# Retention and shared expert placed between the expert tiles, expert rows scattered per token, plain fp32 gate and up projection

**Profile.** One profiled execution on the slowest core, in us unless ns is written; L12 is line 12 of the kernel. 1 busy time (PEld: TensorE's weight loads), 2 busy tenths in 40 slices (PEclk: granted clock), 3 DMA queues, 4 the chain that ended last, 5 costly groups with the idle time before them and its releaser, 6 DMA issues.

```text
span 342.7 us, 6243 instructions
## 1 busy us (share of the span) xinstructions
PE 301.7 (88%) x1528; PEld 227.1 (66%) x1528; DVE 222.6 (65%) x509; ACT 179.2 (52%) x467; POOL 165.0 (48%) x150
## 2 busy tenths in 40 slices
PE   8878778999999999999999999998873478857995
PEld 7635656777777777777777777743533378756894
DVE  4589358756665566556665788858943755927567
ACT  1675065777677767777677776654343122122110
POOL 1467367343334333343334430209888886787610
PEclk9999699999999999999999999999997576566556
DMA  6997129998988999999999993123122333232300
GB/s 199 382 348 264 33 66 349 358 297 292 296 250 281 300 300 288 293 303 296 304 293 291 320 347 99 48 69 116 49 71 68 92 94 88 83 105 77 93 16 31
DMA packets 35702, 68.09 MB, mean 199 GB/s; under 512 B 6203, under 2 KB 22919, under 8 KB 35664
## 3 DMA queue, kind: packets, MB, share of 16 engines
q1 hardware_dynamic: 29856, 52.35, 46.3%
q0 software_dynamic: 5824, 15.48, 14.7%
HBM read 59.61 MB, written 12.32 MB: 210 GB/s over the span
## 4 chain that ended last, share of the span: by engine, by line
PE 62%; DVE 12%; POOL 11%; issue 10%; DMA 3%; ACT 0%; SPq 0%; POOLq 0%; DVEq 0%
PE ps L1204 21%; PE ps L1233 12%; PE ps L1232 8%; POOL w_split L451 6%; PE ps L1214 4%; PE ps L1190 4%; DVE aT L1055 3%; PE ps L1302 3%; POOL early_w L451 3%; PE ps L1316 2%; DVE one_hots L768 2%; DMA digits<-table,gcol 2%; PE ps L1348 2%; DMA x_slab<-in_x 1%; POOL sact_lo L517 1%
## 5 line engine op out<-in xcount | busy, mean ns | idle before, releaser
L442 POOL DMA_INDIRECT digits<-table,gcol x66 | 69.6, 1054 | 111.0 <-DVE gcol L938 102.9
L1204 PE MATMUL ps<-w_split,xT_both 128*128 128x352 f32 x396 | 81.7, 341 | 1.4 <-ACT xT_both L581 1.4
L1204 PEld LDWEIGHTS ps<-w_split,xT_both 128*128 128x128 f32 x396 | 62.1, 188 | 23.3 <-issue 23.0
L813 DVE SCALAR_TENSOR_TENSOR act<-ps,digits,sg 128x176 f32<-128x176 f32 x64 | 25.6, 400 | 54.5 <-ACT sg L587 51.6
L821 DVE TENSOR_TENSOR w_split<-w_ring,w_split 128x704 fp32r<-128x704 f32 x66 | 58.4, 884 | 1.5 <-ACT w_split L575 0.5
L575 ACT CAST w_split<-w_ring 128x704 fp32r<-128x704 f32 x66 | 51.8, 784 | 0.0
L600 ACT COPY y<-ps 128x256 f32<-128x256 f32 x66 | 24.6, 373 | 43.4 <-PE ps L1233 42.7
L1233 PE MATMUL ps<-w_slab,aT 48*128 48x256 f32 x132 | 45.9, 428 | 0.0
L675 ACT ACTIVATE qbd_hi<-x_slab,k 128x128 fp32r<-128x128 f32 x64 | 20.5, 390 | 47.7 <-PE ps L1316 47.7
L451 POOL DMA_INDIRECT w_split<-routed,key_idx x36 | 38.6, 1071 | 12.8 <-issue 9.8
L1232 PE MATMUL ps<-w_ring,aT 128*128 128x256 f32 x132 | 39.7, 382 | 0.0
(11 more groups left out here) (172 smaller groups left out, 477.6 us busy)
## 6 DMA issues: line engine op xcount, KB each, us to landing
w_ring<-in_w SPq DMA_DIRECT2D x66, 480.0 KB, 4.1
routed<-y SPq DMA_DIRECT2D x66, 128.0 KB
w_slab<-in_w SPq DMA_DIRECT2D x66, 48.0 KB, 4.7
digits<-table,gcol POOLq DMA_INDIRECT x66, 4.8
x_slab<-in_x SPq DMA_DIRECT2D x4, 256.0 KB, 3.4
table<-tab_slab POOLq DMA_DIRECT2D x1, 1024.0 KB, 8.4
resid<-in_x SPq DMA_DIRECT2D x1, 1024.0 KB, 8.6
tab_slab<-resid SPq DMA_DIRECT2D x2, 512.0 KB, 4.4
```

The source lines that it names most:

```text
L442: pool.indirect_dma_start(out=rows[:, r, :], out_offset=None, in_=table, in_offset=bass.IndirectOffsetOnAxis(ap=gcol[:, r:r + 1], axis=0), ...
L1204: ins = mm(ps[2 + k % 2][:, 0:2 * F], rr(a[:, k % 2, h * P:(h + 1) * P]), rr(b[:, k % (2 if b is w_lo else 4), h * 2 * F:(h + 1) * 2 * F]) ...
```

**Timings so far.**

| what | value |
|---|---|
| time, median of 3 runs | 344.91 us (343.03 to 345.27) |
| span of the profiled execution | 342.7 us |
| TensorE matmul busy | 301.7 us (88%) |
| VectorE busy | 222.6 us (65%) |
| ScalarE busy | 179.2 us (52%) |
| GpSimd busy | 165.0 us (48%) |
| data moved | 68.09 MB, mean 199 GB/s |

**Task.**

```python
xn = layernorm(x)
q, k, v = xn @ Wq + bq, xn @ Wk + bk, xn @ Wv + bv     # 8 heads of 32
# retention, per head with decay g:  out_i = sum_(j<=i) g^(i-j) (q_i . k_j) v_j
scores = softmax(xn @ gate_w.T)                        # 64 experts
w, ids = top_k(scores, 6);  w = w / sum(w)
routed = sum over the 6 experts e of w_e * (silu(xn @ Wg[e]) * (xn @ Wu[e])) @ Wd[e]   # inner width 176
shared = (silu(xn @ Sg) * (xn @ Su)) @ Sd              # inner width 352
out = x + retention(q, k, v) + routed + shared
```

**Modification.** The rolled loops become straight code of 65 tiles (one extra tile instead of two). Gate and up are two plain fp32 matmuls; the high and low halves are made no more. The down weights are split 96 and 80 rows. The shared expert (12 half blocks) and the retention of chunks 0 to 4 (five pieces each) are put between tiles: half blocks at tiles 2 to 13, pieces at every second tile from 14 to 62; chunks 5 to 7 follow the last tile. Scores are 8 matmuls of contraction 32 per chunk in plain fp32, with the decay folded into q and k, and the shared down projection is plain fp32. Each tile's rows are scattered by GpSimd to the place (token, which of its 6), so that each chunk's parts come back with one plain load; the table has 64 more columns with these places. The ring has 12 slots, and the rows of a token are added in halves on VectorE (6 chunks) and GpSimd (2 chunks).

```diff
-RING = 16
+RING = 12
+FIRST_LOADS = 6
...
-W1C = 2 * 2 * F + H
-RESID_ROWS = T + P
-Y_BUFS = 4
+W1C = 4 * F
+W2C = 2 * H
+AHEAD = 8
...
+PLAN = {}
+for _m in range(6):
+    PLAN[2 + 2 * _m] = (("shared_gate", _m),)
+    PLAN[3 + 2 * _m] = (("shared_up", _m),)
+LOOP_CHUNKS = 5
+for _c in range(LOOP_CHUNKS):
+    for _k, _p in enumerate(("keys", "scores", "shared_down", "values0", "values1")):
+        PLAN[14 + 10 * _c + 2 * _k] = ((_p, _c),)
+TAIL_CHUNKS = range(LOOP_CHUNKS, NC)
...
+    parts = nc.dram_tensor("parts", [T * TOPK, H], f32, kind="Internal").ap()
...
+            sp.wait_ge(sw_out, n_ov * 16 + 16)
+            for b in range(Y_BUFS):
+                sp.wait_ge(y_out[b], y_stored(b))
...
+                sp.dma_start(part_sb[:, c % PARTS, :], parts_v[:, c, :]).then_inc(parts_in[c % PARTS], 16)
...
+            def scatter(t):
+                b = t % Y_BUFS
+                pool.wait_ge(y_sb, t + 1)
+                pool.wait_ge(sidx_ready, t + 1)
+                pool.indirect_dma_start(
+                    out=parts, out_offset=bass.IndirectOffsetOnAxis(ap=sidx[:, t:t + 1], axis=0),
+                    in_=y[:, b, :], in_offset=None,
+                    bounds_check=T * TOPK - 1, oob_is_err=False).then_inc(y_out[b], 16)
...
+                    gather(t + AHEAD)
+                if t >= 2:
+                    scatter(t - 2)
...
-                nc.scalar.copy(rr(w_hi[:, k % 4, :]), w1_sb[:, k % RING, 0:4 * F]).then_inc(whi_sb, 1)
...
+                nc.scalar.copy(xT[:, t % 2, :], ps[XA][:, 0:H]).then_inc(xT_sb, 1)
...
-                V.tensor_tensor(rr(w_lo[:, k % 2, :]), w1_sb[:, k % RING, 0:4 * F], w_hi[:, k % 4, :],
-                                ALU.subtract).then_inc(wlo_sb, 1)
...
-                V.tensor_tensor(rr(xT_lo[:, k % 2, :]), ps[k % 2][:, 0:H], xT[:, k % 2, :], ALU.subtract)\
-                    .then_inc(xlo_sb, 1)
...
+            def mask_scores(c):
+                dve.wait_ge(s_ps, c + 1)
+                if c >= 1:
+                    dve.wait_ge(o_ps, c)
+                for h in range(HG):
+                    ins = V.tensor_tensor(pT[:, h, :].rearrange("p (g i) -> p g i", g=NG),
+                                          ps[D0 + h][:, 0:NG * P].rearrange("p (g i) -> p g i", g=NG),
+                                          c_32("causal").unsqueeze(1).to_broadcast([P, NG, P]), ALU.mult)
+                ins.then_inc(p_sb, 1)
+
...
+                part = part_sb[:, c % PARTS, :]
+                dve.wait_ge(parts_in[c % PARTS], 16 * (c // PARTS + 1))
+                link(V.tensor_tensor(part[:, 0:3 * H], part[:, 0:3 * H], part[:, 3 * H:6 * H], ALU.add))
+                link(V.tensor_tensor(part[:, 0:H], part[:, 0:H], part[:, H:2 * H], ALU.add))
+                link(V.tensor_tensor(part[:, 0:H], part[:, 0:H], part[:, 2 * H:3 * H], ALU.add))
+                dve.wait_ge(o_sb, c + 1)
+                V.tensor_tensor(x_sb[:, c, :], x_sb[:, c, :], part[:, 0:H], ALU.add).then_inc(res_sb, 1)
...
-            gather_parts(0)
...
-                for n, (a, b, ready) in enumerate(((xT, w_hi, None), (xT_lo, w_hi, xlo_sb), (xT, w_lo, wlo_sb))):
-                    if ready is not None:
-                        pe.wait_ge(ready, t + 1)
-                    for h in range(NG):
-                        ins = mm(ps[2 + k % 2][:, 0:2 * F], rr(a[:, k % 2, h * P:(h + 1) * P]),
-                                 rr(b[:, k % (2 if b is w_lo else 4), h * 2 * F:(h + 1) * 2 * F]),
-                                 start=(n == 0 and h == 0), stop=(n == 2 and h == NG - 1))
+                for h in range(NG):
+                    ins = mm(bank[:, 0:2 * F], xT[:, xb, h * P:(h + 1) * P], w1_sb[:, slot, h * 2 * F:(h + 1) * 2 * F],
+                             start=(h == 0), stop=(h == NG - 1))
...
+            def down(t, b, slot):
                 pe.wait_ge(aT_sb, t + 1)
-                mm(ps[6 + k % 2][:, 0:H], aT[:, k % 2, 0:P], w1_sb[:, slot, 4 * F:W1C], start=True, stop=False)
-                mm(ps[6 + k % 2][:, 0:H], aT[0:F2, k % 2, P:2 * P], w2_sb[0:F2, slot, :],
...
+            def shared_half(m, o, done):
+                n, f = m // 3, m % 3
+                w = fw_of(f)
+                at = o * FS + f * FSP
+                if m >= 2:
+                    pe.wait_ge(sact_sb, m - 1)
+                for k in range(NG):
+                    ins = mm(ps[D0 + 2 * (m % 2) + o][0:w, :], sgu_sb[:, k, at:at + w], xnT[:, k, n * 512:(n + 1) * 512],
+                             start=(k == 0), stop=(k == NG - 1))
+                ins.then_inc(done, 1)
+
...
+            def scores(c):
+                pe.wait_ge(kT_sb, c + 1)
+                pe.wait_ge(q_scaled, 2 * (c // 4) + 2)
+                if states_before(c + 1):
+                    pe.wait_ge(st_sb, states_before(c + 1))
+                if c >= 1:
+                    pe.wait_ge(o_sb, c)
+                else:
+                    pe.wait_ge(extra_ready, EXTRA)
+                for g in range(NG):
+                    for h in range(HG):
+                        part = slice(h * D, (h + 1) * D)
+                        ins = mm(ps[D0 + h][:, g * P:(g + 1) * P], kT[part, c % 2, g * P:(g + 1) * P],
+                                 qT[part, g, c * P:(c + 1) * P], start=True, stop=True)
+                ins.then_inc(s_ps, 1)
+
...
+            def shared_down(c):
+                pe.wait_ge(p_sb, c + 1)
+                pe.wait_ge(sact_sb, 3 * (c // 4) + 3)
+                for f in range(3):
+                    w = fw_of(f)
+                    mm(ps[D0][:, 0:H], sact[0:w, f, c * P:(c + 1) * P], sdn_sb[0:w, f, :], start=(f == 0), stop=False)
+
+            def values(c, g):
+                m = c % SEQ_CHUNKS
+                if m > 0:
+                    mm(ps[D0][:, g * P:(g + 1) * P], qT[:, g, c * P:(c + 1) * P],
+                       state[:, (m + 1) % 2, g * P:(g + 1) * P], start=False, stop=False)
+                for h in range(HG):
+                    at = g * P + h * D
+                    ins = mm(ps[D0][:, at:at + D], pT[:, h, g * P:(g + 1) * P], kv[:, c, H + at:H + at + D],
+                             start=False, stop=(h == HG - 1 and g == NG - 1))
+                if g == NG - 1:
+                    ins.then_inc(o_ps, 1)
+
...
+            for t in range(TILES):
+                if t + 1 < TILES:
+                    tile_gate_up(t + 1)
+                if t + 2 < TILES:
+                    tile_trans_x(t + 2)
+                if t >= 1:
+                    tile_down(t - 1)
...
-                        for n, (a, b) in enumerate(((sact_hi, sdn_hi), (sact_lo, sdn_hi), (sact_hi, sdn_lo))):
-                            mm(bank[:, 0:H], rr(a[0:fw, f, c * P:(c + 1) * P]), rr(b[0:fw, f, :]),
-                               start=(f == 0 and n == 0), stop=False)
...
```

More of the change, by code:

```diff
@@ L37 @@
 SKIP = 4096
-SUM_CHUNKS = 3
+WARM_UP = 14
+PACE = 3
+LOOP_PACE = 2
+LO_POOL = 3
+LISTED_AT = 12
+POOL_SUMS = (2, 4)
 C32 = {}
 _at = 0
-for _n, _w in (("ident", P), ("mask8", 8), ("padrow", 1), ("iota_e", E), ("slot_e", E), ("slot_x", E), ("iota_s", P), ("hmask", HG),
-               ("gc", NG), ("bdmask", P), ("kscale", H), ("qscale", NG * P), ("decay", HEADS * P)):
+for _n, _w in (("ident", P), ("mask8", 8), ("iota_e", E), ("iota_s", P), ("ones_before", NC), ("causal", P),
+               ("kscale", H), ("qscale", NG * P), ("bdg", H)):
     C32[_n] = (_at, _at + _w)
@@ L61, with states_before, fw_of @@
 C16W = _at
+PLAN = {}
[7 more added lines that the diff above has]
+TAIL_CHUNKS = range(LOOP_CHUNKS, NC)
+def states_before(c):
+    return sum(1 for n in range(c) if n % SEQ_CHUNKS < SEQ_CHUNKS - 1)
+def fw_of(f):
+    return min(FSP, FS - f * FSP)
 def build(nc, x, wq, wkv, bq, bkv, gate, sgu, sdn, w1, w2, c32, c16, out):
@@ L118, in build @@
         gate_sb = sb("gate_sb", [P, NG, E])
-        early_w = slab("early_w", 3 * NG * H)
-        wq_sb = view(early_w, 0, NG, H)
-        wkv_sb = view(early_w, NG * H, NG, 2 * H)
+        with nc.sbuf_tensor("early_w", [P, 3 * NG * H], f32) as early_w:
+            wq_sb = view(early_w, 0, NG, H)
+            wkv_sb = view(early_w, NG * H, NG, 2 * H)
+        xT = sb("xT", [P, 2, H])
+        slab("end_of_early_w", 2 * H)
+        aT = sb("aT", [P, 2, 2 * P])
         bq_sb = sb("bq_sb", [P, NG])
@@ L140, in build @@
         hi_h = view(digits, 2 * NE + NE // 2, NE, dt=f16)
[L141 to L146, removed]
+        rows = view(digits, 0, AHEAD, ROW)
         top8 = sb("top8", [P, NC, 8])
@@ L181, in build @@
             pass
[L183 to L190, removed]
+        w1_slab = slab("w1_ring", RING * W1C)
@@ L191, in build @@
+        w1_sb = view(w1_slab, 0, RING, W1C)
+        part_sb = view(w1_slab, 0, PARTS, TOPK * H)
+        with nc.sbuf_tensor("first_w2_slots", [P, FIRST_LOADS * W2C], f32), \
+                nc.sbuf_tensor("wkv_hi", [P, NG, 2 * H], f32) as wkv_hi, \
                 nc.sbuf_tensor("wkv_lo", [P, NG, 2 * H], f32) as wkv_lo:
             pass
```

(255 more changed lines are left out.)

775 lines of the change are left out of this document (183 added, 592 removed).

**Outcome.** Faster: a run takes 13.3% less time than it did.

| | before | after |
|---|---|---|
| time, median | 344.91 us | 298.49 us |
| span of the profiled execution | 342.7 us | 298.6 us |
| first gate and up | 48.84 us | 49.27 us |
| last tile ends | 228 us | 260 us |
| behind the tiles | 114 us | 38 us |

The ratio is 0.867, 95% interval 0.8627 to 0.8713: 46 us less. I had predicted 326 us, between 313 and 342. Some runs of a kernel fell in a slower state, about 2% longer; the ratio rests on the fast runs, the medians are of all.

The account below looks back on a forecast made before the run. TensorE was taken as the limit between first and last tile; 57 us prologue, 182 for 65 tiles, 21 + 36 for inserted work and 30 for the end gave 326 us, 80% between 313 and 342.

Parts of the forecast that it names:

- The direction: Whole kernel: faster by over 1% at chance 0.87, within 1% at 0.04, slower by over 1% at 0.09.
- Where the tiles begin: Ahead of the tiles: a prologue of 57 us, with the tile stretch of the kernel before starting at 56.86 us.
- A tile takes about 2.8: Tile loop: gate and up rise from 1.08 to about 1.3 us, down matmuls stay near 1.1; 65 x 2.8 = 182 us.
- My way to slower: Tiles: 352 column fp32 matmul costs 0.88, tile 3.3 us, pieces make TensorE wait; about 360 us; slower by over 1%: 0.09.
- Shared expert 21 us: Between tiles: shared gate and up add 21 us of TensorE time, 24 matmuls of 0.88 us.
- Five chunks at about 7: Retention between tiles: 36 us for five chunks; each has down matmuls 1.7, eight scores 2.4, state and values 3.
- Since TensorE has no room there it is added in full: Tile loop: work moved between tiles adds its whole TensorE time, 21 + 36 us.
- The end, 30 us: Behind the last tile: three last chunks chained through TensorE, ScalarE and VectorE, about 10 us each, loads and sums beside.

**Why the prediction was wrong.**

The direction held: work behind the last tile, where the clock was about 0.6 and TensorE waited for GpSimd and VectorE, was moved between the tiles, and the gathers went. The time fell by 46 us where I had 19, and lies under my range. These are the steps:

- **Where the tiles begin: misread.** I took the first gate and up of the chain of waits, at 56.86 us, as the first tile. The timeline has that one at 48.84; the chain merely enters TensorE late. The sum has 8 us too much ahead of the tiles.
- **"A tile takes about 2.8": wrong, and the largest term.** It takes 2.49, 20 us over 65 tiles. I put a plain fp32 matmul of 352 columns at 0.65 us; it takes 0.60. And I said that the down matmuls stay near 1.1 us. They took 0.52 and 0.63 because of the split of 128 and 48 rows: the weight load of the 48 row matmul, and that of the matmul behind it, begin only together with their matmuls, after 0.33 us in which no load ran. Split 96 and 80 they take 0.44 and 0.43, and the load of the second begins 0.21 us ahead of its matmul. With the old split put back into the kernel after, the two took 0.53 and 0.63 again and the span grew from 298.6 to 320.0 us. With plain fp32 put alone into the kernel before, and so with the old split, a tile took 2.88 us and the kernel 356.4, 11.5 over before: there my price of a tile would have been near. The Trainium skill (TensorE: Matmul & The Clock Gate, Step-by-step: what each phase is for) says that the engine issues weight loads ahead where row groups don't conflict or the background buffer takes them. The trace agrees for 96 and 80 rows (0.21 us ahead) and shows no such lead for 48 (both at 151.98 us in the kernel before).
- **My way to slower did not come.** It had a 352 column matmul at 0.88 us and a tile of 3.3, and TensorE waiting in each piece. The matmul took 0.60 us (0.65 with the old split), and from 50 to 258 us TensorE waited for other engines for 2.2 us in all.
- **Shared expert 21 us: right** (20.6).
- **"Five chunks at about 7": too dear.** A chunk takes 4.8 us between tiles, 12 us less in all. I priced eight score matmuls of 128 columns at 2.4 us; they take 0.76. They contract 32 rows each, on four different quarters of the rows. Two full matmuls of 128 columns take 0.45 us in the same trace, so eight one after the other would take 1.8 (an estimate). The three down matmuls, priced at 1.7, take 1.30. The Trainium skill (TensorE: Matmul & The Clock Gate, Why this matters for your kernels) says that matmuls of 32 rows on separate row groups run at the same time; the trace agrees in kind, with a factor of 2.4.
- **"Since TensorE has no room there it is added in full": right for this kernel as it stands** (TensorE is busy without a gap), but wrong as an account of the saving. With all pieces behind the tiles again, the 65 tiles took 184 us, though TensorE needs 162: GpSimd issued a gather and a scatter for each tile, 2.64 us, one behind the other without a pause, beside DMA at 92 to 95%. The pieces filled about 18 us of that.
- **The end, 30 us: too short.** It took 38: three chunks of 9.6 us, then 9 us of sums and stores.

Together: -8 - 20 - 12 + 8 = -32, and 4 to 5 us more in the first and last tiles.

**The main cause of the 46 us is that the 48 gathers behind the tiles are gone.** It was tried from both sides, and most of the gain hung on it in both. With plain loads of the same size in their place, alone in the kernel before, the kernel took 310.6 us, 34 less (this leaves out whose rows are summed). The gathers had kept GpSimd for about 62 of the 114 us behind the tiles, and TensorE's largest wait, 15.4 us, was for the low half of q, which GpSimd makes between them; without them that wait was gone and the clock of the chunks rose from about 0.6 to 0.93 and more. With 48 gathers instead of the 8 plain loads in the kernel after, it took 335.2, 37 more: GpSimd needs 1.3 us for each, none can start before the last tile is stored, and from 300 us on no matmul is left to run beside them.

**The place of the work comes second, and its own worth stays open.** With shared expert and retention put back behind the tiles and all else kept, the kernel takes 347.7 us, no less than the 344.9 before. So the other parts of the change together give nothing without the placement. But part of these 49 us belongs to the new code and not to the place. The new chunks cost 10.5 us each behind the tiles, with TensorE at a mean clock of 0.59, and 4.8 between them. The old chunks took only 6.5 us behind the tiles once the gathers were gone. And the scatter, which makes the plain loads possible, brings GpSimd to 2.64 us a tile, more than TensorE needs, so that tiles without pieces between them wait for rows. The kernel after is 12 us ahead of the kernel before with plain loads (298.5 against 310.6); that is what placement, scatter, split and cheaper arithmetic bring on top together. The placement alone in the kernel before was not run. The parts don't add up: 49, 37 and 21 us taken out singly are more than the 46 gained.

**What to carry to other kernels.**

Look first for work that can't start before everything else is done and stands on one engine, here gathers that need every result: taking it away was worth 34 us with nothing else changed. When you move work between tiles, price the pieces by TensorE's time at full clock, and check each engine's time per tile, here GpSimd's 2.64 us of issuing against TensorE's 2.49: the pieces are partly free where another engine sets the pace. Before pricing a matmul from its neighbour's row, take the contraction rows into account too: a remainder of 48 rows cost 0.28 us per tile in its two matmuls, and a split of 96 and 80 gave it back. Try an edit where its engine is the one that is full; the same split was worth nothing in the kernel before (with 32 KB more to load per tile) and at least 21 us in the kernel after.

**What the runs showed of the hardware.**

- Behind the tiles the granted clock was 0.57 to 0.66 in the kernel before (280 to 343 us), with TensorE busy for 14 to 17 of 20 us, and 0.93 to 0.99 in the same kernel with plain loads, at 20.2 to 20.3 of 24 us busy. The same three fp32r score matmuls took 0.78 us at the high clock (265.66 to 266.44 in the kernel before with plain loads) and 1.42 at the low one (288.46 to 289.88 in the kernel before).
- An indirect gather or scatter of 128 rows kept GpSimd for 1.0 us with 0.3 to the next, in the tiles as behind them (means of 1.01 to 1.07 us; single ones up to 2.6).
- While GpSimd added parts (271 to 280 us of the kernel after), three of VectorE's adds of 256 columns took 0.83 to 1.91 us instead of 0.42:

```profile
274.51 0.83 DVE L856 TENSOR_TENSOR w_ring<-w_ring 128x256 f32<-128x256 f32 x1
275.37 0.83 DVE L857 TENSOR_TENSOR w_ring<-w_ring 128x256 f32<-128x256 f32 x1
276.24 1.91 DVE L859 TENSOR_TENSOR x_sb<-x_sb,w_ring 128x256 f32<-128x256 f32 x1
...
284.52 0.42 DVE L856 TENSOR_TENSOR w_ring<-w_ring 128x256 f32<-128x256 f32 x1
```
